# Finer stretches where a full attention hands over to a windowed one, and first loads from two queues

## The chip, the cores and the metric

One core of a Trainium2 chip runs the whole kernel. The metric is the device time of one execution in microseconds (us), lower is better. The engines are called here by the names of the profile: PE (TensorE), DVE (VectorE), ACT (ScalarE), POOL (GpSimd) and SP (SyncE, which here only issues DMAs).

## What is computed

The input x has 8 sequences of 512 tokens and 128 channels, all in fp32. The reference, cut to its frame:

```python
x = L0_attn_hidden_states                      # (8, 512, 128)
x = layernorm(x + attn(x, Wq, Wk, Wv, Wo))     # 8 heads of 32 over 2 KV heads, rope on 8 of 32, out * silu(gate), then Wo
def ffn(x):
    for l in range(2):                         # two layers
        # windowed attention: 8 heads of 64, windows of 64 tokens that look one window back,
        # normalised and rotated q and k, softmax, wo, residual
        # then layernorm, a * gelu(g) with 341 hidden units, residual
        ...
    return x
x = layernorm(x + ffn(x))
```

## The kernel before

There are two parts, each written as one program per engine. Semaphores alone order the engines. `Signal.at(n, k)` gives the count that stands for "k of batch n are done"; SP adds a starting count to each of these semaphores before anything else (L221 and L1029).

**Part one, `global_attention`** (L103). `over_batches` (L205) runs `head` for batch 0, then `batch` 8 times (the middle six in a loop), then `drain` for batch 7. `head` is the way in: PE turns the first input over (`piece` "xT", L365), multiplies it with the q, k and v weights (L369) and with the gate weights (L371), and turns q and k (L378). ACT reads each of these results out of PSUM (`read_piece`, L578 to L590; its `tanh` for the gate is L584). DVE rotates (L722 to L725), splits numbers in a high and a low part for exact products (L732, L738, L740) and forms the gate (L747). POOL copies two parts (L270, L275). In `batch` the engines interleave the scores and maxima of one batch with the remains of the batch before and the way in of the next.

Before `head`, PE waits for 7 loads together and for POOL's five fills (L335 and L336), ACT for the fills (L700), and DVE for the loads, for `xtok` (the whole input once more, 2 MB, L231) and for the fills (L704 to L706). SP issues all loads, in the order of L223 to L231, then those of part two (`early.load`: xpos, mask, the first layer's weights, L1031, L1032, L1022 to L1025), then that of the next batch's input (L248).

`drain` (PE L546, ACT L685, DVE L844, POOL L321) is the end of batch 7: the last exponentials, the weighted sums of the second KV group (`weighted`, L412 and L415), reciprocals and gates (L755, L759), POOL's product (`gated`, L282), the output projection (L423), residual and statistics (L766, L771, L774), the inverse deviation on POOL (`deviation`, L295 and L298), `normalise` (L779), the turning of the result (L430) and ACT's two copies of it into `xs` (`keep_result`, L682 and L683), which part two reads.

**Part two, `windowed_ffn`** (L871), runs per layer a windowed attention over tiles of 128 tokens (`over_tiles`, L989: 32 tiles per layer, the first 8 written out, then a loop), and then the feed-forward part. A tile is pipelined over several steps: step t handles projection and rotation of tile t, the scores of tile t-2, the division of tile t-3, and so on. The step of each engine, in the order of its work, where (k) means tile t-k:

- PE (L1297): turn keys (2) L1231; q and k projection (0) L1199; scores (2) L1243 and L1253; turn probabilities (4 and 3) L1269; output projection (5) L1294; v projection (0) L1210; turn queries (1) L1220; weighted sum (4) L1281.
- ACT (L1457): copies of kT (2) L1436, qT (2) L1430, v (1) L1425; squares (0) L1419; copies of oT (5) and pT (4 and 3) L1450; exponentials (2) L1443.
- DVE (L1569): sums of squares (1) L1534; reciprocals and division (3) L1554, L1560; maxima and biases (2) L1539, L1548; residual (5); rotation (0) L1527 to L1529.
- POOL (L1136): add keys (2) L1127; clamp (2) L1110; copy of the input tile (0) L1103; inverse norm (2) L1115; scale keys (2) L1134; add queries (1) L1121.

**What joins the two.** In layer 0 `over_tiles` is a generator: it gives control back after each of the first 8 steps (L994 to L998). `advance(program)` (L98) runs it to the next such place. So the order of work at the join is written out by hand in the four `drain` functions: between two pieces of part one stands a whole step of part two, and whatever is left of part two follows at the end. As an example, the order on DVE before:

```python
for half in range(2):
    reciprocals(n, rden_chain, 1, half)
gates(n, p, rden_chain, 1)
advance(following_part)     # step 2
residual(n, norm, HEAD_BANK)
statistics(norm)
advance(following_part)     # step 3
normalise(n, norm)
```

On PE the rest of part two starts only when ACT has copied the result of batch 7 (L566), because the bank that held it is that of the weighted sum of part two.

## Time and profile before

| | |
|---|---|
| three runs | 1157.68, 1159.63 (median), 1161.04 us |
| the profiled execution | 1157.34 us |
| its span, first to last instruction | 1155.5 us |
| of the execution outside the span | 1.8 us |
| mean granted clock of PE | 0.979 of full speed |

Times in the rows are microseconds from the start of the span, unless ns is written. A row of the timeline gives start, length, engine, line, operation, output <- inputs and how many instructions it merges (their lengths together); in square brackets it has the idle time of the engine before it and what ended that. "issue" is time in which nothing that the profile shows was waited for. The first full attention takes the first 409 us or so, the join lies between about 392 and 445.

### The profile page before, as it was taken

Reading aid. Unit: us, or ns where it says so; the run is one execution under the profiler, and the core shown is the slowest. Engines: PE = TensorE matmul, PEld = TensorE weight load, DVE = VectorE, ACT = ScalarE, POOL = GpSimd, SP = SyncE. Lnnn points to the kernel's source line nnn. Section 1 sums busy time; section 2 is a strip of 40 time slices with the busy share of each in tenths; the row PEclk is TensorE's granted clock in tenths of the full one; section 3 lists DMA queues with packets and bytes.
Section 4 is the critical chain, followed back from the end, with each engine's and each line's share of the span. In section 5 each row is a group of like instructions: output and inputs, shape, how many; then the busy total and the mean of one; then the engine's idle time right before and its main releaser. Section 6 shows DMA issues by size and latency. Waiting matters only on the chain.

```text
span 1155.5 us, 28201 instructions
## 1 busy us (share of the span) xinstructions
PE 1037.2 (90%) x8896; PEld 624.2 (54%) x8896; DVE 901.2 (78%) x1416; ACT 787.0 (68%) x2012; POOL 591.2 (51%) x541
## 2 busy tenths in 40 slices
PE   4899999999998969999999979986999999997995
PEld 2445455454553336666666665433666666666442
DVE  2658778778785687999999965656999999995785
ACT  3555665666665458999999974226999999996344
POOL 4001101011010377999999952118899999993222
PEclk9999999999999999999999999998999999998998
DMA  6000000000000011111111101010111111110001
GB/s 176 1 10 2 10 10 0 9 9 0 9 1 1 1 47 23 35 29 36 27 36 27 35 20 40 1 28 19 31 38 27 36 27 36 27 30 17 0 28 47
DMA packets 62066, 28.63 MB, mean 25 GB/s; under 512 B 41098, under 2 KB 52148, under 8 KB 62004
## 3 DMA queue, kind: packets, MB, share of 16 engines
q1 hardware_dynamic: 62004, 27.86, 11.3%
q8 instruction: 33, 0.54, 0.2%
q14 instruction: 29, 0.24, 0.1%
HBM read 8.82 MB, written 2.10 MB: 9 GB/s over the span
## 4 chain that ended last, share of the span: by engine, by line
PE 50%; issue 17%; DVE 16%; POOL 7%; ACT 4%; DMA 3%; SPq 1%; DVEq 1%; POOLq 1%; ACTq 0%
PE ps_b L1199 6%; PE ps_b L1347 6%; PE ps_a L412 5%; PE ps_a L391 4%; PE ps_a L415 4%; PE ps_a L402 4%; PE ps_b L1356 4%; PE ps_b L1269 3%; DVE b_ss L1534 3%; PE ps_b L1253 3%; PE ps_b L1294 3%; POOL b_qk L1134 3%; DVE a_nmax L712 3%; PE ps_a L378 2%; DVE b_rc L1527 2%
## 5 line engine op out<-in xcount | busy, mean ns | idle before, releaser
L1443 ACT ACTIVATE b_probs<-ps_b,b_bias,b_rn 128x128 f32<-128x128 f32 x512 | 226.4, 465 | 19.1 <-DVE b_bias L1548 19.1
L712 DVE TENSOR_REDUCE a_nmax<-ps_a 128x2 fp32r<-128x1024 f32 x128 | 156.1, 1219 | 83.6 <-PE ps_a L391 69.1
L600 ACT ACTIVATE a_probs<-ps_a 128x512 f32<-128x512 f32 x256 | 145.0, 601 | 98.3 <-PE ps_a L402 97.1
L1115 POOL TENSOR_TENSOR b_rn<-b_rn,b_mhalf 128x16 f32<-128x16 f32 x64 | 187.2, 2925 | 0.7 <-POOL b_rn L1110 0.7
L1560 DVE TENSOR_TENSOR b_probs<-b_probs,b_rden 128x512 f32<-128x512 f32 x128 | 145.4, 1175 | 2.2
L282 POOL TENSOR_TENSOR a_og<-a_outs,a_rden 128x512 f32<-128x512 f32 x16 | 20.4, 1277 | 245.1 <-DVE a_rden L759 245.1
L1199 PE MATMUL ps_b<-b_wqkv,b_hT 128*128 128x512 f32 x256 | 127.1, 621 | 5.4 <-DVE b_rs L1529 5.4
L1121 POOL TENSOR_TENSOR b_qk<-b_rc,b_rs 128x512 f32<-128x512 f32 x64 | 81.4, 1272 | 64.4 <-DVE b_rs L1529 64.3
L402 PE MATMUL ps_a<-a_qT,a_kT 97*128 97x512 f32 x256 | 108.6, 465 | 4.1 <-ACT a_probs L600 3.2
L1443 ACT ACTIVATION_READ_ACCUMULATOR b_probs<-ps_b,b_bias,b_rn 128x1 f32 x512 | 108.3, 211 | 0.0
L1127 POOL TENSOR_TENSOR b_qk<-b_rc,b_rs 128x512 f32<-128x512 f32 x64 | 107.0, 1672 | 0.0
L391 PE MATMUL ps_a<-a_kT,a_qT 96*128 96x512 f32 x256 | 90.8, 436 | 10.3 <-DVE a_nmax L712 8.8
L1347 PE MATMUL ps_b<-c_hg,c_w 128*128 128x512 f32 (+1 forms) x192 | 90.4, 595 | 4.1 <-issue 3.1
L1539 DVE TENSOR_REDUCE b_nmax<-ps_b 128x8 f32<-128x1024 f32 x64 | 77.6, 1213 | 19.5 <-PE ps_b L1253 19.2
L1450 ACT COPY b_pT<-ps_b 128x512 f32<-128x512 f32 x128 | 69.4, 590 | 30.6 <-PE ps_b L1269 30.5
L1419 ACT ACTIVATE b_sq<-ps_b 128x1024 f32<-128x1024 f32 x64 | 65.8, 1027 | 31.5 <-PE ps_b L1199 29.0
L1527 DVE TENSOR_TENSOR b_rc<-ps_b,b_tab 128x1024 f32<-128x1024 f32 x64 | 78.3, 1224 | 10.1 <-ACT b_sq L1419 8.5
L1485 ACT ACTIVATE c_gelu<-ps_b,c_cols 128x512 f32<-128x512 f32 (+1 forms) x48 | 32.9, 686 | 73.7 <-PE ps_b L1347 62.4
L1231 PE MATMUL ps_b<-ident_sb,b_qk 128*128 128x128 f32 x256 | 42.5, 290 | 41.2 <-POOL b_qk L1134 38.7
L1534 DVE TENSOR_REDUCE b_ss<-b_sq 128x16 f32<-128x1024 f32 x64 | 77.3, 1208 | 0.0
L402 PEld LDWEIGHTS ps_a<-a_qT,a_kT 97*128 97x128 f32 x256 | 47.4, 190 | 53.8 <-ACT a_probs L600 25.1
L1269 PE MATMUL ps_b<-ident_sb,b_probs 128*128 128x128 f32 x512 | 72.1, 284 | 4.6 <-DVE b_probs L1560 4.6
(122 smaller groups left out, 2259.8 us busy)
## 6 DMA issues: line engine op xcount, KB each, us to landing
b_vmix<-b_v SPq DMA_DIRECT2D x128, 128.0 KB, 2.3
a_qT<-a_nmax SPq DMA_DIRECT2D x256, 0.5 KB, 2.0
a_xstage<-in_x SPq DMA_DIRECT2D x8, 256.0 KB, 2.8
out_x<-xtok SPq DMA_DIRECT2D x8, 256.0 KB, 2.3
b_wqkv<-in_wqkv SPq DMA_DIRECT2D x2, 768.0 KB, 5.9
c_w<-in_w SPq DMA_DIRECT2D x2, 341.0 KB
b_xpos<-in_xpos SPq DMA_DIRECT2D x1, 512.0 KB, 7.3
b_wo<-in_lwo SPq DMA_DIRECT2D x2, 256.0 KB, 5.9
```

Source lines behind the costliest of these rows:

```text
L391: last = pe.matmul(ps[:, S_BANK + t, :], queries, kT[p][0:SPLIT, h // G, :], start=True, stop=True)
L402: pe.matmul(ps[:, ST_BANK + i % NST, :], kT[p][0:SPLIT + 1, h // G, t * P:(t + 1) * P], qT[0:SPLIT + 1, h, :], start=True, stop=True).then ...
L600: act.activation(probs[:, h // G, h % G, t, :], ps[:, ST_BANK + i % NST, :], ACT.Exp, scale=SM_SCALE).then_inc(exp_ready.sem, 1)
L712: dve.tensor_reduce(nmax[:, h, 2 * half:2 * half + 2], ps[:, S_BANK:S_BANK + 2, :], AX_X, ALU.max, negate=True).then_inc(max_ready.sem, 1)
L1115: pool.tensor_tensor(rn[:, t, :], rn[:, t, :], mhalf[:], ALU.pow).then_inc(rn_link.sem, 1)
L1127: pool.tensor_tensor(qk[:, p, 1, :], rc[:, p, 1, :], rs[:, p, 1, :], ALU.add).then_inc(k_link.sem, 1)
L1199: last = pe.matmul(ps[:, QK_BANK + j, :], hT[:, t, :], wqkv[:, j * INNER:(j + 1) * INNER], start=True, stop=True)
L1269: last = pe.transpose(x_bank(f"p{r}")[:, a * P:(a + 1) * P], probs[:, t % 2, r * PAIRS + a, :], ident[:])
L1347: pe.matmul(ps[0:m, up_bank(n, i, a), :], w1[:, a * HID + i * P:a * HID + i * P + m], hg[:, n % 2], start=True, stop=True).then_inc(up_don ...
L1443: act.activation(probs[:, t % 2, e, :], ps[:, S_BANK + r, a * P:(a + 1) * P], ACT.Exp, scale=rn[:, t, h:h + 1], bias=bias[:, t % 2, e:e + ...
L1534: dve.tensor_reduce(ss[:, t, :], sq[:, t % 2, :].rearrange("p (h d) -> p h d", d=LD), AX_X, ALU.add).then_inc(ss_ready.sem, 1)
L1560: dve.tensor_tensor(x, x, rden[:, t % 2, heads, :].to_broadcast([P, PAIRS, P]), ALU.mult).then_inc(p_ready[r].sem, 1)
```

## The change

Three things are changed.

**The start.** The loads of the q, k and v weights (L225 to L227) move from SP's queue to ACT's, where they are the first things that ACT does. The identity and these three get semaphores of their own. PE waits at first for the identity alone, then before the first "qkv" piece for its weights, and before the first "gate" piece for the other three loads and POOL's fills. DVE waits at first only for those three loads; it waits for `xtok` at the end of `head`. ACT waits for one of POOL's fills instead of five, and then does one small Tanh (128x32, into a buffer that is overwritten later) ahead of its first copy.

**The stretches.** A step of part two gives control back twice where it did once: on PE ahead of the weighted sum (4) and at its end, on ACT ahead of the exponentials and at the end, on DVE behind the division and at the end, on POOL ahead of "add queries" and at the end.

**The order in the four drains**, in steps of part two (2a is the first stretch of step 2, 2b its second):

| engine | before | after |
|---|---|---|
| PE | step 0, sums 0 1 2, step 1, sum 3, step 2, out_project, step 3, turn_result, wait for xs, rest | step 0, sums 0 1, step 1, sums 2 3, step 2, out_project, step 3, turn_result, 4a, wait for xs, rest |
| ACT | steps 0 1, keep dens and outs, steps 2 3, keep_result, rest | steps 0 1, keep dens and outs, steps 2 3, 4a, keep_result, rest |
| DVE | gates 0, steps 0 1, reciprocals and gates 1, step 2, residual and statistics, step 3, normalise and copy, rest | gates 0, steps 0 1, 2a, reciprocals and gates 1, 2b, residual and statistics, 3a, normalise and copy, rest |
| POOL | step 0, gated 0, steps 1 2, gated 1, step 3, deviation, rest | step 0, clear, 1a, gated 0, 1b, step 2, 3a, gated 1, 3b, deviation, rest |

`clear` (L1092, two fills) stands before step 1 in both. The diff, cut to what is told here:

```diff
-def advance(program):
-    next(program, None)
+def advance(program, stretches=1):
+    for _ in range(stretches):
+        next(program, None)
...
-        sp.dma_start(ident[:], io["ident"]).then_inc(consts_in, 16)
-        sp.dma_start(wqkv[:, 0:H * D], io["wq"][:, 0:H * D]).then_inc(consts_in, 16)
-        sp.dma_start(wqkv[:, H * D:NQK], io["wk"]).then_inc(consts_in, 16)
-        sp.dma_start(wqkv[:, NQK:NQKV], io["wv"]).then_inc(consts_in, 16)
+        sp.dma_start(ident[:], io["ident"]).then_inc(ident_in, 16)
...
-    CONSTS = 7 * 16
+    CONSTS = 3 * 16
...
         def drain(n, p):                      # gpsimd
-            advance(following_part)
+            advance(following_part, 3)
             gated(n, 0)
-            advance(following_part)
-            advance(following_part)
+            advance(following_part, 4)
             gated(n, 1)
             advance(following_part)
             deviation(n)
...
-        pe.wait_ge(consts_in, CONSTS)
-        pe.wait_ge(consts_set, SETS)
+        pe.wait_ge(ident_in, 16)
...
+                if name == ("qkv", 0):
+                    pe.wait_ge(wqkv_in, 3 * 16)
+                if name == ("gate", 0):
+                    pe.wait_ge(consts_in, CONSTS)
+                    pe.wait_ge(consts_set, SETS)
...
+            advance(following_part, 2)        # tensor
+            weighted(n, p, 1, 0, HEAD_BANK)
+            weighted(n, p, 1, 1, HEAD_BANK)
+            pe.wait_ge(xs_ready.sem, xs_ready.at(n - 1, 2))
+            advance(following_part, 2)
+            weighted(n, p, 1, 2, HEAD_BANK)
+            weighted(n, p, 1, 3, HEAD_BANK)
+            pe.wait_ge(outs_ready.sem, outs_ready.at(n, 2 * KV))
+            advance(following_part, 2)
+            out_project(n, HEAD_BANK)
+            advance(following_part, 2)
+            turn_result(n, HEAD_BANK)
             advance(following_part)
...
-            advance(following_part)           # scalar
-            advance(following_part)
+            advance(following_part, 4)
             keep(n, 1, dens, HEAD_BANK)
             keep(n, 1, outs, O_BANK)
-            advance(following_part)
-            advance(following_part)
+            advance(following_part, 5)
             keep_result(n, HEAD_BANK)
...
-        act.wait_ge(consts_set, SETS)
+        act.dma_start(wqkv[:, 0:H * D], io["wq"][:, 0:H * D]).then_inc(wqkv_in, 16)
+        act.dma_start(wqkv[:, H * D:NQK], io["wk"]).then_inc(wqkv_in, 16)
+        act.dma_start(wqkv[:, NQK:NQKV], io["wv"]).then_inc(wqkv_in, 16)
+        act.wait_ge(consts_set, 1)
+        act.activation(tanh[:, 0:D], ones32[:], ACT.Tanh)
...
         dve.wait_ge(consts_in, CONSTS)
-        dve.wait_ge(xtok_in, 16)
-        dve.wait_ge(consts_set, SETS)
...
+            dve.wait_ge(xtok_in, 16)          # end of head
...
-            advance(following_part)           # drain, ahead of reciprocals of group 1
-            advance(following_part)
+            advance(following_part, 5)
```

The yields that the steps of part two get stand where "The stretches" says.

## Rows read from the trace of the kernel before

**Rows 1.** The page: busy time of each engine.

```profile
PE 1037.2 (90%) x8896; PEld 624.2 (54%) x8896; DVE 901.2 (78%) x1416; ACT 787.0 (68%) x2012; POOL 591.2 (51%) x541
```

**Rows 2.** Busy time by stretch: stretch, length, engines (instructions), PE clock, DMA share, GB/s.

```profile
414.00:445.00 31.00, 20.33 (x173) 12.38 (x171) 22.91 (x39) 18.37 (x60) 23.77 (x21) 0.83 0.08 18
440.00:540.00 100.00, 94.35 (x1177) 66.17 (x1169) 93.92 (x130) 91.58 (x277) 88.90 (x69) 1.00 0.14 33
```

**Rows 3.** Timeline of the start.

```profile
1.97 0.45 SPq L223 DMA_DIRECT2D a_xstage<-in_x  x1
7.82 1.11 PE L365 MATMUL ps_a<-ident_sb,a_xstage 128*128 128x128 f32 x4 [7.82 <-DMA a_wo<-in_wo]
...
9.02 1.28 ACT L578 ACT_TABLE_LOAD   x1 [9.02 <-PE ps_a L365]
10.32 0.59 ACT L578 COPY a_xT<-ps_a 128x512 f32<-128x512 f32 x1
...
15.86 0.48 ACT L581 COPY a_qkv<-ps_a 128x384 f32<-128x384 f32 x1 [0.18 <-PE ps_a L369]
...
16.83 0.49 DVE L722 TENSOR_TENSOR a_rot<-a_qkv,a_rope 128x320 f32<-128x320 f32 x1 [16.83 <-DMA xtok<-in_x]
```

**Rows 4.** DMA issues of the first microseconds: size, us from issue to landing.

```profile
a_xstage<-in_x SPq DMA_DIRECT2D x1, 256.0 KB, 2.8
ident_sb<-in_ident SPq DMA_DIRECT2D x1, 64.0 KB, 2.5
...
xtok<-in_x SPq DMA_DIRECT2D x1, 0.5 KB, 10.6
```

**Rows 5.** The same, of the second batch's input, issued at 15.7.

```profile
a_xstage<-in_x SPq DMA_DIRECT2D x1, 256.0 KB, 6.8
```

**Rows 6.** Groups on ACT: the table load of the first attention.

```profile
L578 ACT ACT_TABLE_LOAD x1 | 1.3, 1283 | 9.0 <-PE ps_a L365 9.0
```

**Rows 7.** Timeline of the join, up to the second "turn keys".

```profile
408.50 0.59 ACT L606 COPY a_outs<-ps_a 128x512 f32<-128x512 f32 x1
...
413.13 1.21 DVE L1534 TENSOR_REDUCE b_ss<-b_sq 128x16 f32<-128x1024 f32 x1
413.42 1.26 POOL L282 TENSOR_TENSOR a_og<-a_outs,a_rden 128x512 f32<-128x512 f32 x1 [3.76 <-DVE a_rden L759]
...
414.74 2.05 PE L423 MATMUL ps_a<-a_wo,a_og 128*128 128x128 f32 x16 [0.51 <-POOL a_og L282]
...
415.86 1.21 DVE L1527 TENSOR_TENSOR b_rc<-ps_b,b_tab 128x1024 f32<-128x1024 f32 x1
...
419.91 0.38 DVE L774 BATCH_NORM_AGGREGATE a_mv<-a_stats 128x2 f32<-128x6 f32 x4
...
420.52 0.63 PE L1231 MATMUL ps_b<-ident_sb,b_qk 128*128 128x128 f32 x4 [3.73 <-POOL b_qk L1134]
```

**Rows 8.** Timeline of the join, from the division of tile 0 to the third tile's exponentials.

```profile
421.54 1.29 DVE L1560 TENSOR_TENSOR b_probs<-b_probs,b_rden 128x512 f32<-128x512 f32 x2
...
425.81 1.23 DVE L1539 TENSOR_REDUCE b_nmax<-ps_b 128x8 f32<-128x1024 f32 x1 [2.98 <-PE ps_b L1253]
...
429.49 3.01 DVE L779 TENSOR_SCALAR a_y<-a_y,a_mv,a_rstd 128x128 f32<-128x128 f32 x4
...
432.56 1.11 PE L430 MATMUL ps_a<-ident_sb,a_y 128*128 128x128 f32 x4 [4.91 <-DVE a_y L779]
...
434.95 1.12 PE L1231 MATMUL ps_b<-ident_sb,b_qk 128*128 128x128 f32 x4 [1.27 <-ACT xs L683]
...
435.86 3.11 PE L1199 MATMUL ps_b<-b_wqkv,b_hT 128*128 128x512 f32 x4
...
441.76 0.47 ACT L1443 ACTIVATE b_probs<-ps_b,b_bias,b_rn 128x128 f32<-128x128 f32 x1
```

**Rows 9.** Timeline: `normalise` of the batch before.

```profile
387.55 1.11 DVE L779 TENSOR_SCALAR a_y<-a_y,a_mv,a_rstd 128x128 f32<-128x128 f32 x4 [0.57 <-POOL a_rstd L298]
```

**Rows 10.** A short stretch of the join, columns as in rows 2.

```profile
436.00:438.00 2.00, 2.00 (x4) 0.87 (x3) 0.00 (x0) 1.56 (x3) 2.00 (x1) 0.50 0.00 0
```

**Rows 11.** Timeline of PE in the loop of part two.

```profile
494.92 1.88 PE L1199 MATMUL ps_b<-b_wqkv,b_hT 128*128 128x512 f32 x4
```

**Rows 12.** The page: the inverse norm; busy, mean ns of one, idle before and its releaser.

```profile
L1115 POOL TENSOR_TENSOR b_rn<-b_rn,b_mhalf 128x16 f32<-128x16 f32 x64 | 187.2, 2925 | 0.7 <-POOL b_rn L1110 0.7
```

**Rows 13.** Groups on ACT from 440 to 640: busy, mean ns, idle before.

```profile
L1450 ACT COPY b_pT<-ps_b 128x512 f32<-128x512 f32 x48 | 25.8, 589 | 7.1 <-PE ps_b L1269 7.1
L1419 ACT ACTIVATE b_sq<-ps_b 128x1024 f32<-128x1024 f32 x25 | 25.7, 1027 | 5.2 <-PE ps_b L1199 4.2
```

More of the change, by code:

```diff
@@ L177, in global_attention @@
     mhalf = sb("a_mhalf", [P, TT])
+    ident_in = sems.enter_context(nc.semaphore("ident_in"))
+    wqkv_in = sems.enter_context(nc.semaphore("wqkv_in"))
     consts_in = sems.enter_context(nc.semaphore("consts_in"))
@@ L554, in drain @@
             pe.wait_ge(outs_ready.sem, outs_ready.at(n, 1))
-            advance(following_part)
-            for t in range(TT - 1):
-                weighted(n, p, 1, t, HEAD_BANK)
-            pe.wait_ge(xs_ready.sem, xs_ready.at(n - 1, 2))
-            advance(following_part)
-            weighted(n, p, 1, TT - 1, HEAD_BANK)
-            pe.wait_ge(outs_ready.sem, outs_ready.at(n, 2 * KV))
-            advance(following_part)
-            out_project(n, HEAD_BANK)
-            advance(following_part)
-            turn_result(n, HEAD_BANK)
+            advance(following_part, 2)
[10 more added lines that the diff above has]
+            turn_result(n, HEAD_BANK)
+            advance(following_part)
             pe.wait_ge(xs_ready.sem, xs_ready.at(n, 2))
@@ L689, in drain @@
             keep(n, 0, outs, O_BANK)
-            advance(following_part)
-            advance(following_part)
+            advance(following_part, 4)
             keep(n, 1, dens, HEAD_BANK)
             keep(n, 1, outs, O_BANK)
-            advance(following_part)
-            advance(following_part)
+            advance(following_part, 5)
             keep_result(n, HEAD_BANK)
@@ L849, in drain @@
             gates(n, p, rden_chain, 0)
-            advance(following_part)
-            advance(following_part)
+            advance(following_part, 5)
             for half in range(2):
@@ L994, in over_tiles @@
         for i in range(2 * TT):
-            step(l * B + i // TT, i // TT, i % TT, lambda lag, i=i: lag <= i)
+            for _ in step(l * B + i // TT, i // TT, i % TT, lambda lag, i=i: lag <= i):
+                if l == 0:
+                    yield
             between(i)
-            if l == 0:
-                yield
         with engine.Fori(0, B - 2) as m:
             for t in range(TT):
-                step(m + (l * B + 2), m + 2, t, lambda lag: True)
+                for _ in step(m + (l * B + 2), m + 2, t, lambda lag: True):
+                    pass
         for i in range(OUT_LAG):
-            step(l * B + (B + i // TT), B + i // TT, i % TT, lambda lag, i=i: lag > i)
+            for _ in step(l * B + (B + i // TT), B + i // TT, i % TT, lambda lag, i=i: lag > i):
+                pass
             between(i - OUT_LAG)
@@ L1048, in step @@
                 mix_v(*back(n, t, MIX_LAG))
+            yield
         for l in range(LAYERS):
@@ L1146, in step @@
                 scale_keys(*back(n, t, KADD_LAG))
+            yield
             if there(QADD_LAG):
                 add_queries(*back(n, t, QADD_LAG))
+            yield
         def scales(n):
@@ L1312, in step @@
                 turn_q(*back(n, t, Q_LAG), there)
+            yield
             if there(PV_LAG):
                 weighted(*back(n, t, PV_LAG))
+            yield
         def turn_h(n, b):
@@ L1470, in step @@
                     keep_pT(*back(n, t, P_LAG[r]), r)
+            yield
             if there(EXP_LAG):
@@ L1473, in step @@
                 exponentials(*back(n, t, EXP_LAG), 0)
+            yield
         def scale_h(n):
@@ L1575, in step @@
                 divide(*back(n, t, DIV_LAG), 0)
+            yield
             if there(MAX_LAG):
@@ L1583, in step @@
                 rotate(*back(n, t, ROT_LAG))
+            yield
         def statistics(n):
```

## The prediction

> **What bounds the kernel now.** I read the page first: PE is busy 90% of the span and no engine is idle for long [rows 1], so the sum of work says little about a change that only moves waits. Second, the busy time by stretch. In the loop of part two (440 to 540) all four compute engines are busy at 89 to 94%; at the join (414 to 445) PE is busy for 20.3 of 31 us, DVE for 22.9, ACT for 18.4, and PE's mean clock is 0.83 [rows 2]. So the join is bound by an order of work, not by an engine. Third, the timeline of the start, where DVE does nothing until 16.83 [rows 3]. Those two places are the ones that the change touches. A microsecond saved at either should reach the end undiminished as long as the stretches behind it are chains of their own: nothing in them waits for a fixed time, and their loads are issued long before use.
>
> **The start, step by step.** PE's first work begins at 7.82, when the last of the seven loads (wo) lands, though the input was issued at 1.97 and takes 2.8 us, so it is there at 4.8; the identity takes 2.5 [rows 3, 4]. SP issues it about half a microsecond later, so it lands at about 5.0. After the change PE begins at 5.05 (I take 5.1, for the 192 KB of weights that travel beside): **2.7 us** earlier. ACT's q, k and v weights are issued before SP's first load and, by the same 2.5 us, are there first. The three loads and the fills that "gate" needs are due only behind four "qkv" pieces and are covered by them.
>
> ACT's table load takes 1.28 us, between PE's turned input and ACT's copy of it, at 9.02 [rows 3]. There is one in all of the first attention [rows 6]. Asked for by the small Tanh it happens while ACT has nothing to do before 6.2: **1.3 us** gone. The three issues ahead of it cost ACT some 1.4 us (0.45 each, as SP's [rows 3]) and the load ends by about 4. Behind the load the copy begins at 10.32, 0.02 us after its end at 10.30, so nothing else goes with it [rows 3]. The Trainium skill ("ScalarE: Activation LUTs", What ACT_TABLE_LOAD costs) gives 1283 ns for the load and 1380 ns for a drain with it, 2.66 us in total; by that the start would gain 1.4 us more, but the trace has no drain here, and I go by the row.
>
> DVE begins at 16.83, released by xtok, while the last "qkv" copy ends at 16.34 [rows 3]. The wait for xtok moves to the end of `head`, over 6 us later on DVE, and xtok, which takes 10.6 us to land [rows 4] and is issued earlier now, is there by then, so it costs nothing: **0.5 us** more. From PE's beginning to the end of the last copy it is 8.5 us, and 7.2 without the table load. DVE would begin at 5.1 + 7.2 + 0.05 = 12.3 to 12.4, which is 4.5 us earlier. What comes next is the same chain (rotate, split, POOL's copies, PE's turning), and the next input, issued at 15.7 with 6.8 us to land [rows 5], is issued earlier too and held nobody up before. I take **4.2**, for a little crowding on the queues. The bounds: 5.0 at most (the issue gaps close fully); at least 0.3, if the first input took the 6.8 us of the crowded load [rows 5] and not 2.8. The second is far off, since the queues carry little before 5 us; I hold 3.0 for the low end that I believe.
>
> **The join, step by step**, against the old times.
>
> 1. PE puts the projection of tile 1 ahead of the third weighted sum, 1.8 us earlier. Squares and rotation of tile 1 follow, and DVE has its sum (1.21 us) done before `outs` is there at 409.1, where DVE waited. Before, this sum stood at 413.13, in front of tile 0's maxima [rows 7]. **Maxima, bias, exponentials of tile 0 and the rotation of tile 2 come 1.2 us earlier.**
> 2. POOL does the keys of tile 1 before its product for the output projection. The chain add, clamp, copy, inverse norm (2.93 [rows 12]), scale ends at about 414.5 by the lengths of the trace; so the product (1.26) begins at 414.5, not 413.42, and out_project at 415.85, not 414.74 [rows 7]. **A loss of 1.1 us** for the residual. DVE is at its rotation, which began at 415.86 before [rows 7], until about 417.1 anyway, and out_project ends at 417.9: residual at 417.9, not 418.2.
> 3. In return "turn keys" of tile 1 finds its keys ready right behind out_project, at 417.9; before it waited for POOL until 420.52, after 3.7 us of idle PE [rows 7]. The scores of tile 1 are done by about 421.5 (before 425.8).
> 4. DVE: statistics to 420.1 (before 420.3 [rows 7]), sum of tile 2 to 421.5, division of tile 0. The division took 1.29 us for both halves [rows 8]; beside POOL's adds it can take twice that. I take 423.5. Then `normalise`, which before came after maxima 1 and rotation 3, at 429.49. It took 3.01 us there [rows 8] and 1.11 in the batch before, when POOL did nothing [rows 9]; now POOL ends its add of tile 2 at about 423.3 and goes on with tiny operands. I take 1.4: to 424.9. The Trainium skill ("SBUF — State Buffer", Who interferes with whom) says that DVE and POOL lock a pair of ports for a whole instruction, and that who comes first blocks the other. By that rule an unlucky order would give the 3.01 again, 1.6 us later, which I keep in the range.
> 5. The result is turned at 425.0 (before 432.56 [rows 8]). The maxima of tile 1 begin at 425.4 (before 425.81), so rotation 3 ends at 429.3. **This is the new limit**: the projection of tile 4 needs it. Projection 4 starts at 429.4, where before it was held by ACT's two copies of the result and began at 435.86 [rows 8]: 6.5 us. Scaled keys of tile 2 are due from POOL at 428.0 and don't hold it.
> 6. ACT now copies the result only behind 4a. Its exponentials of tile 1 end at 430.4; then three copies (0.6 each), squares (1.03) and two pT copies (0.59 each) [rows 13], then the two copies of the result, 1.2 us, which were laid over a pause and now are on a busy engine: 435.6 for the exponentials of tile 2, against 441.76 [rows 8]. **6.1 us.** From there on ACT, DVE and PE run at over 91% [rows 2], and the gain stays as it is.
> 7. The clock. Between 436 and 438 PE was granted 0.50, the lower of its levels, 1.2 GHz, after it had been idle from about 428 to 432.5, and projection 4 took 3.11 us [rows 8, 10], where it takes 1.88 at full clock [rows 11]. After the change PE is idle from about 425.6 to 428. If the clock falls again, "turn probabilities" and so pT come later and the exponentials start at about 436.7: 5.0 us. If it holds, 6.1. I take **5.7**. The ends are 3.1 (step 4's 1.6 us and the clock both lost, and a little more) and 7.7 (all 6.5 of step 5 kept, and 1.2 of clock).
>
> **The sum.** 4.2 + 5.7 = 9.9 us. The profiled execution took 1157.34, 1.8 over its span, and lies 0.2% under the median of the three runs. From it: 1147.4; from the median: 1149.7. I take 1148.5. With the ends, 3.0 + 3.1 and 5.0 + 7.7, the run is between 1144.6 and 1153.5. A measurement of this kernel can tell about 0.3%, 3.5 us, from no change.
>
> **The rivals.**
>
> - **Only the start counts (10%).** Behind the join the loop has its own chain: if the pipeline of the first tiles is held by POOL (inverse norm 2.93, two adds, scale per tile) and not by PE, the 5.7 are given back by step 6. Against it: POOL is at 89% in the loop, the least of the four [rows 2], and its keys come before the rotation in step 5. Time 1159.6 or 1157.3 less 4.2, about 1154.5.
> - **Only the join counts (6%).** The first input lands at 7 to 8 as the second one would [rows 5], because two queues compete. Then PE starts no earlier and only table load and xtok are won, 1.8 us: 1148.5 + 2.4 = 1151; with these lost as well 1153.
> - **Tanh first brings another table, slower (4%).** Now one load serves copies, Tanh and Exp [rows 6]. The table is chosen at the first activation that needs one. If a Tanh chooses a table without Exp, each of the 16 gate Tanhs (two per batch) stands between Exps and costs two loads, 32 x 1.28 = 41 us on ACT. ACT has pauses in the first attention, so perhaps half is hidden: +20 - 9.9, about 1169. It decides from some 8 loads on the path on. The Trainium skill ("ScalarE: Activation LUTs", Table sets: the hidden batching unit) lists Tanh both in the set of Exp and in one of Sigmoid, so the choice exists; it changes no number here.
> - **Nothing that can be told (6%).** The join's 1.1 us of step 2 and a port lock in step 4 hit the path together, a slower clock phase elsewhere eats the rest: 1156 to 1160.
>
> **How the numbers follow.** The forecast has 74%. Its bounds give 1144.6 to 1153.5; the two rivals with one gain reach 1155. I give 1144 to 1154.5, which leaves out the nearly unchanged and the slow case and the far part of the one with the start alone. Faster by over 0.3%: the forecast, most of the next two: 0.88. Same: 0.08. Slower: 0.04.
>
> **What would show it.** At the start: PE's first matmul at 5.1, a table load before it, DVE's first instruction at 12.4. At the join: "turn keys" 1 right behind out_project at (start of the join shifted by 4.2) 417.9, normalise before the maxima of tile 1, projection 4 6 to 6.5 us nearer to the end of the first attention, its exponentials 5 to 6 us. I am wrong if ACT has more than four table loads, if PE still starts after 7, or if the distance from one projection to the next behind tile 4 is over 8.7 us for several tiles.

## The result, and the profile after

The changed kernel takes 1147.8 us in the median of four runs (1146.88 to 1149.76), the kernel before 1160.34 on the same chip (1157.68 to 1161.38). The ratio is 0.9903, with a 95% interval of 0.9884 to 0.9921: 11.3 us less, give or take 2.2 (the two medians alone lie 12.5 apart). Set beside it once more, in a later series, it gave 0.990 (0.9881 to 0.9918). The forecast was 1148.5, with 74% on its case; the range was 1144 to 1154.5.

The profiled execution has a span of 1146.3 us where it was 1155.5. To see where the 9.2 us come from I cut each trace at two events that every version has: ACT's last copy of `outs` (the row at 408.50 in [rows 7]), and PE's projection of tile 13. Each number is a start in a timeline or a difference of two.

| us | start to last copy of outs | from there to projection 13 | from there to the end | span |
|---|---|---|---|---|
| before | 408.50 | 103.22 | 643.8 | 1155.5 |
| changed | 406.05 | 97.58 | 642.7 | 1146.3 |
| changed, traced a second time | 403.95 | 97.78 | 644.4 | 1146.1 |

The middle column is the join, and both traces agree on it: 5.6 and 5.4 us. The first column is the start, 2.5 us in one trace and 4.6 in the other. The last holds nothing that was changed; over the traces of this kernel and of the runs below it moves between 639.5 and 645.1.

The runs below add traces of the same two pieces. In eight traces with the new start (one without the small Tanh) the copy of outs begins at 403.95 to 406.53, 405.4 in the mean; in three with the old start at 408.50 to 409.93, 409.0 in the mean: 3.6 us. The distance to projection 13 is 97.4 to 97.8 in five traces with the join of the changed kernel and 98.7 in a sixth, and 103.2, 103.2 and 104.3 in three with the old join, so a single trace of a join can be off by 1 us.

The times show 11.3 us and the traces 9.2. Part of it is the trace of before, whose execution (1157.34) was 3 us under the median of 1160.34; whether the rest is more than chance stays open. The mean granted clock of whole executions is 0.978 to 0.982 in the nine of the changed kernel and 0.974 to 0.976 in the seven of run 1, which has the old join.

**The start.** The timeline of the changed kernel, for comparison with [rows 3]:

```profile
2.12 1.28 ACT L707 ACT_TABLE_LOAD   x1 [2.12 <-issue]
...
3.42 0.23 ACT L707 ACTIVATE a_tanh<-a_ones 128x32 f32<-128x32 f32 x1
...
5.08 1.12 PE L363 MATMUL ps_a<-ident_sb,a_xstage 128*128 128x128 f32 x4 [5.08 <-DMA ident_sb<-in_ident]
6.23 0.58 ACT L583 COPY a_xT<-ps_a 128x512 f32<-128x512 f32 x1 [2.59 <-PE ps_a L363]
...
12.46 0.48 ACT L586 COPY a_qkv<-ps_a 128x384 f32<-128x384 f32 x1 [0.80 <-PE ps_a L367]
...
13.05 0.49 DVE L727 TENSOR_TENSOR a_rot<-a_qkv,a_rope 128x320 f32<-128x320 f32 x1 [13.05 <-ACT a_qkv L586]
```

PE starts at 5.08, 2.7 us earlier, released by the identity and no longer by wo. The table load lies at 2.12, in ACT's idle time. DVE starts at 13.05, released by the copy that it needs. The landing times answer to [rows 4] (KB, then us from issue to landing):

```profile
a_xstage<-in_x SPq DMA_DIRECT2D x1, 256.0 KB, 2.9
a_wqkv<-in_wq ACTq DMA_DIRECT2D x1, 128.0 KB, 2.1
ident_sb<-in_ident SPq DMA_DIRECT2D x1, 64.0 KB, 2.6
```

Two queues at once did not slow the first input: 2.9 us and not 2.8. Whether the second queue gains anything no run shows. On SP's queue, in the kernel before, the last of the q, k and v weights was issued at 3.96:

```profile
a_wqkv<-in_wv SPq DMA_DIRECT2D x1, 32.0 KB, 2.2
```

It was there at about 6.2. The changed kernel's first "qkv" matmul begins at 6.96, so by these rows the separate waits would give PE its early start with one queue too (an estimate). The second queue lets xtok be issued at 4.68 and not 6.11, which matters only while DVE waits for it early (run 10).

In the second trace DVE starts at 12.27 instead.

The program is the same; what differs is how soon the pace of the first matmuls doubles. ACT's copies of the four qkv pieces follow each other at 1.28 us throughout in the first trace, and at 1.28, 1.15 and 0.65 in the second. It looks like the step from the lower clock to the higher, but the granted clock reads 1.00 over all of these matmuls in both traces, so they don't show it. Behind them the granted clock does differ. Here are the two stretches 16 to 26 and 26 to 36, first of the changed kernel, then of its second trace (columns as in [rows 2]; the third from the end is PE's granted clock, where 1.00 is 2.4 GHz and 0.50 is 1.2 GHz):

```profile
16.00:26.00 10.00, 6.68 (x32) 5.55 (x32) 3.18 (x3) 4.46 (x8) 7.74 (x14) 0.67 0.41 136
26.00:36.00 10.00, 7.11 (x31) 5.26 (x30) 5.54 (x5) 3.24 (x6) 0.00 (x0) 0.83 0.05 0
```

```profile
16.00:26.00 10.00, 6.47 (x32) 5.14 (x32) 3.27 (x4) 4.36 (x8) 6.98 (x14) 0.83 0.43 141
26.00:36.00 10.00, 7.65 (x36) 5.28 (x36) 5.71 (x6) 4.67 (x9) 0.00 (x0) 1.00 0.06 0
```

The first has more time at the lower level, 1.2 GHz, in both. Its first maxima begin at 26.34, those of the second at 25.14 (29.50 before).

**The join.** Timeline of the changed kernel; the rows answer to [rows 7, 8]:

```profile
406.05 0.59 ACT L611 COPY a_outs<-ps_a 128x512 f32<-128x512 f32 x1
...
410.68 1.22 DVE L1553 TENSOR_REDUCE b_nmax<-ps_b 128x8 f32<-128x1024 f32 x1
...
411.86 1.26 POOL L282 TENSOR_TENSOR a_og<-a_outs,a_rden 128x512 f32<-128x512 f32 x1
411.93 1.21 DVE L1562 TENSOR_TENSOR b_bias<-b_nmax,b_rn 128x8 f32<-128x8 f32 x1
413.07 1.21 DVE L1541 TENSOR_TENSOR b_rc<-ps_b,b_tab 128x1024 f32<-128x1024 f32 x1
...
415.06 0.60 PE L1241 MATMUL ps_b<-ident_sb,b_qk 128*128 128x128 f32 x4
...
418.75 2.37 DVE L1574 TENSOR_TENSOR b_probs<-b_probs,b_rden 128x512 f32<-128x512 f32 x2
```

```profile
421.04 1.11 DVE L784 TENSOR_SCALAR a_y<-a_y,a_mv,a_rstd 128x128 f32<-128x128 f32 x4
...
422.20 0.66 PE L428 MATMUL ps_a<-ident_sb,a_y 128*128 128x128 f32 x4 [0.65 <-DVE a_y L784]
...
422.63 1.22 DVE L1553 TENSOR_REDUCE b_nmax<-ps_b 128x8 f32<-128x1024 f32 x1
...
425.68 1.09 PE L1241 MATMUL ps_b<-ident_sb,b_qk 128*128 128x128 f32 x4 [2.83 <-POOL b_qk L1142]
...
426.56 3.08 PE L1209 MATMUL ps_b<-b_wqkv,b_hT 128*128 128x512 f32 x4
...
432.44 0.59 ACT L687 COPY xs<-ps_a 64x512 f32<-64x512 f32 x1
433.05 0.58 ACT L688 COPY xs<-ps_a 64x512 f32<-64x512 f32 x1
...
433.65 0.46 ACT L1455 ACTIVATE b_probs<-ps_b,b_bias,b_rn 128x128 f32<-128x128 f32 x1
```

Projection 4 (L1209) begins 20.5 us after the copy of outs, where it was 27.4. The exponentials of tile 2 begin after 27.6, where it was 33.3. ACT copies the result only at 432.44, though it was turned at 422.9. Two stretches of the same length, each from a little behind the copy of outs on, show the work packed closer (before, then changed): ACT is busy for 21.4 us in place of 16.8, DVE for 27.6 in place of 23.1.

```profile
409.00:440.00 31.00, 20.42 (x168) 11.79 (x168) 23.05 (x36) 16.82 (x48) 24.10 (x21) 0.83 0.17 43
```

```profile
406.00:437.00 31.00, 24.46 (x222) 14.91 (x222) 27.55 (x41) 21.38 (x66) 25.77 (x23) 0.94 0.20 50
```

### The profile page after: what moved, and what is told of

Read it like the earlier page. It is cut to its first block, busy times and chain, and to the rows that moved or that the text cites. A ratio compares the mean times of both kernels' runs of the same rounds, so it can differ in the third digit from the quotient of the medians.

```text
span 1146.3 us, 28203 instructions
## 1 busy us (share of the span) xinstructions
PE 1037.2 (90%) x8896; PEld 624.8 (55%) x8896; DVE 902.2 (79%) x1416; ACT 787.2 (69%) x2013; POOL 590.2 (51%) x541
## 3 DMA queue, kind: packets, MB, share of 16 engines
q1 hardware_dynamic: 61572, 27.66, 11.2%
## 4 chain that ended last, share of the span: by engine, by line
PE 50%; issue 18%; DVE 16%; POOL 8%; ACT 4%; DMA 1%; DVEq 1%; POOLq 1%; SPq 0%; ACTq 0%
PE ps_b L1359 6%; PE ps_b L1209 5%; PE ps_a L410 5%; PE ps_a L389 4%; PE ps_a L413 4%; PE ps_a L400 4%; PE ps_b L1368 4%; DVE b_ss L1548 3%; PE ps_b L1279 3%; POOL b_qk L1142 3%; PE ps_b L1304 3%; DVE a_nmax L717 3%; PE ps_b L1263 3%; PE ps_a L376 2%; DVE b_rc L1541 2%
## 5 line engine op out<-in xcount | busy, mean ns | idle before, releaser
L1209 PE MATMUL ps_b<-b_wqkv,b_hT 128*128 128x512 f32 x256 | 127.0, 620 | 5.4 <-DVE b_rs L1543 5.4
```

The costliest lines, as they stand in the source:

```text
L1209: last = pe.matmul(ps[:, QK_BANK + j, :], hT[:, t, :], wqkv[:, j * INNER:(j + 1) * INNER], start=True, stop=True)
```

## The experiments

Distances written as +x are microseconds from the last copy of outs of the same trace. By them the joins compare, whatever happened before. The granted clock of PE differs from one execution to the next by a few short stretches at the lower level, and the times of one program lie up to 8.5 us apart (run 4: 1142.6 to 1151.13), so that for single parts the distances say more than the times. Each part was traced once, so the sizes of the parts are good to about 1 us, as the old join's 103.2 to 104.3 shows.

Runs 1 to 4 have four to seven executions each, run 11 five. Runs 5 to 10 have a single one, and their times can't carry the sizes of single parts: 1150.84, 1149.57, 1150.96 and 1145.92 for runs 5 to 8, beside 1157.91 of the kernel before; 1161.08 and 1149.22 for runs 9 and 10, beside 1162.05.

### 1. The start alone

The kernel before with the new loads, waits and early Tanh, and the old join: the first half of the diff.

> The start alone: the kernel before with the changed loads, waits and early Tanh, and the old join. Theory A (the gains of start and join add, and the start loses a part to PE's lower clock in the way in): DVE's first rotation at 13.0 to 13.1 against 16.8, the first copy of outs in the join 2.2 to 3.2 us earlier than before, the whole run 2.3 to 3.5 us shorter than before. Theory B (the start's gain is taken up by the loops and all of the 11 us comes from the join): under 1 us shorter than before.

1154.06 us against 1159.2 before, ratio 0.9957 (0.9939 to 0.9975): 5.0 us, give or take 2.1. DVE starts at 13.16, the copy of outs is at 406.53 (2.0 earlier), from there to projection 13 it is 103.18, as before. In its trace PE's clock fell as in the first trace of the changed kernel. The gain in the times is above what theory A had, though its lower end, 2.9, lies within it; the trace is just under it. B falls.

### 2. The join alone

The changed kernel with the start of before: the second half of the diff.

> The join alone: the changed kernel with the old start. Theory A: projection of tile 4 about 6.9 us and exponentials of tile 2 about 5.7 us earlier against the end of the first attention than before; the whole run 5.7 to 7 us shorter than before. Theory B: 10 us or more shorter. Theory C (most of the gain is the start's, the join's is absorbed behind it): under 3 us.

1151.85 us against 1159.2, ratio 0.9939 (0.9917 to 0.996): 7.1 us, give or take 2.5. Copy of outs at 408.56, as before; projection 4 at +20.5, exponentials of tile 2 at +27.6, projection 13 at +97.5. So the join is the same with and without the new start, and the two gains add up: 5.0 + 7.1 = 12.1, measured together 11.3. B and C fall.

### 3. ACT's copies of the result in its pause

```diff
-            advance(following_part, 5)        # scalar
+            advance(following_part, 3)
             keep_result(n, HEAD_BANK)
```

> The changed kernel with ACT's two copies of the result put between its stretches 3a and 3b, ahead of the exponentials of tile 1, where ACT waits 3.25 us now. Theory A (behind the join ACT's chain sets the pace, and the two copies stand on it): exponentials of tile 2 begin right behind the pT copies, 1.1 to 1.2 us earlier, and the distance from projection 5 to 6 falls from 9.6 to about 8.4 us; the whole run 1.2 us shorter than the changed kernel. Rival (PE and DVE set the pace, the copies are hidden): exponentials earlier, but projection 6 where it was, the run unchanged within 0.3 us.

```profile
422.26 0.58 ACT L687 COPY xs<-ps_a 64x512 f32<-64x512 f32 x1 [2.06 <-PE ps_a L428]
...
430.71 1.07 ACT L1462 COPY b_pT<-ps_b 128x512 f32<-128x512 f32 x2 [0.78 <-PE ps_b L1279]
431.68 0.47 ACT L1455 ACTIVATE b_probs<-ps_b,b_bias,b_rn 128x128 f32<-128x128 f32 x1
```

The copy of outs is at 405.42 here, so the exponentials of tile 2 stand at +26.26 (27.60 in the changed kernel). Projection 6 is at +37.46 instead of +38.78, projection 13 at +96.26 instead of +97.58: 1.3 us, and they stay (1.2 to 1.5 against the five traces of the unchanged join). The two copies themselves take 1.2. The distance from projection 5 to 6 fell from 9.6 to 8.5. Behind the join ACT's chain sets the pace. The time of the runs, 1148.91 (ratio 0.9911, 0.9876 to 0.9945), can't show 1.3 us.

### 4. PE kept busy in the way in of batch 0

```diff
                 if k == FIRST_TURN:
+                    for _ in range(6 if isinstance(n, int) and n == 0 else 0):
+                        pe.matmul(ps[:, TAIL_BANK, 0:NQKV], xT[p][:, 0:P], wqkv[:], start=True, stop=True)
                     pe.wait_ge(split_link.sem, split_link.at(n, split_link.per))
```

> The changed kernel with six more 384 column matmuls of the weights in the way in of batch 0, into a PSUM bank that is free then, while PE waits for the split of q and k (13.4 to 18.3). Their result is not used. Theory A (the start lost 1.4 us to the lower clock between 15.9 and 22.6 and again at 30): the 20 turnings take 2.3 to 2.6 us and not 4.47, the first maxima begin at 24.8 to 25.2 and not 26.3, and up to 1.4 us is won in all. Rival (the turnings are held by ACT's copies out of PSUM, one at a time): first maxima within 0.3 us of 26.3.

```profile
12.75 4.03 PE L374 MATMUL ps_a<-a_wqkv,a_xT 128*128 128x384 f32 x12
...
17.94 2.37 PE L378 MATMUL ps_a<-ident_sb,a_q 128*96 128x128 f32 x20 [1.16 <-POOL a_q L275]
...
23.85 1.22 DVE L719 TENSOR_REDUCE a_nmax<-ps_a 128x2 fp32r<-128x1024 f32 x1 [1.33 <-PE ps_a L391]
```

The profile counts each of these fp32 matmuls twice, so the six stand as x12. With the pause filled the granted clock stays at 1.00 from 16 to 24, where it was 0.50 from 16 to 22 in the first trace of the changed kernel. The 20 turnings take 2.37 us and not 4.47, and the first maxima begin at 23.85, 2.5 us before those of the changed kernel and 1.3 before its second trace. The copy of outs is at 402.81, 3.2 and 1.1 us earlier. Not all of it is the turnings': DVE's first rotation was at 12.68 here (13.05 and 12.27 there). From that rotation to the first maxima it is 11.2 us, against 13.3 and 12.9 in the two traces and 12.7 in the kernel before. So the lower clock behind the pause costs 1.7 to 2.1 us, more than the 1.4 expected, and the rival falls. At the join projection 4 took 3.72 us in this run, longer than in the others of this join, and projection 13 is at +98.7. Median 1144.18 against 1159.2, ratio 0.9888 (0.9846 to 0.9929); whether it beats the changed kernel the intervals don't tell.

### 5. POOL's product ahead of the keys of tile 1

```diff
-            advance(following_part, 4)        # gpsimd
+            advance(following_part, 3)
             gated(n, 1)
-            advance(following_part)
+            advance(following_part, 2)
```

> The changed kernel with POOL's order as it was before: the product for the output projection ahead of the keys of tile 1, all else changed. Theory A (the 1.1 us later product costs nothing net, because the keys of tile 1 then hold projection 3): distances from the first group's last copy of outs: product at +4.9 instead of +5.8, projection 3 at +11.5 or later instead of +9.57, scores and all behind it later, the exponentials of tile 2 at +28.5 to +29.5 instead of +27.6. Rival (the order on POOL matters little, DVE's normalise does it): exponentials of tile 2 within 0.4 of +27.6.

```profile
410.46 1.27 POOL L282 TENSOR_TENSOR a_og<-a_outs,a_rden 128x512 f32<-128x512 f32 x1 [4.76 <-DVE a_rden L764]
...
411.43 0.32 DVE L1562 TENSOR_TENSOR b_bias<-b_nmax,b_rn 128x8 f32<-128x8 f32 x1
...
417.57 0.88 PE L1241 MATMUL ps_b<-ident_sb,b_qk 128*128 128x128 f32 x4 [3.74 <-POOL b_qk L1142]
418.24 3.37 PE L1209 MATMUL ps_b<-b_wqkv,b_hT 128*128 128x512 f32 x4
```

Copy of outs at 405.54: the product at +4.9, projection 3 at +12.7 instead of +9.6 after 3.7 us of idle PE. Behind that pause the granted clock is 0.50 (418 to 420), and the projection takes 3.37 us against 1.96. The exponentials of tile 2 are at +29.65, projection 13 at +99.62. POOL's order is worth 2.0 us. Theory A holds, a little stronger than told.

### 6. normalise behind the maxima of tile 1

```diff
             statistics(norm)
-            advance(following_part)           # vector, drain
+            advance(following_part, 2)
             normalise(n, norm)
```

> The changed kernel with DVE's normalise behind the maxima of tile 1 and rotation 3, as before, all else changed. Theory A (normalise first is what lets ACT and PE through early, yet with 4a ahead of the result DVE's order decides little): normalise at +18.5 instead of +15.0, and since projection 4 no longer waits for the result, projection 4 and the exponentials of tile 2 are within 0.7 of +20.5 and +27.6; PE may idle before the turned result. Rival (step 5 of the forecast holds as told): projection 4 comes 3 to 6 us later.

```profile
422.62 3.57 DVE L784 TENSOR_SCALAR a_y<-a_y,a_mv,a_rstd 128x128 f32<-128x128 f32 x4
423.36 1.27 POOL L1129 TENSOR_TENSOR b_qk<-b_rc,b_rs 128x512 f32<-128x512 f32 x1
424.58 1.27 POOL L1135 TENSOR_TENSOR b_qk<-b_rc,b_rs 128x512 f32<-128x512 f32 x1
426.24 1.12 PE L428 MATMUL ps_a<-ident_sb,a_y 128*128 128x128 f32 x4 [6.78 <-DVE a_y L784]
...
428.00 3.10 PE L1209 MATMUL ps_b<-b_wqkv,b_hT 128*128 128x512 f32 x4
```

Copy of outs at 403.95: projection 4 at +24.05 instead of +20.5, exponentials of tile 2 at +31.16, projection 13 at +101.14. The order on DVE is worth 3.6 us, the largest part of the join. My theory for this run fell, the rival, which is step 5 of the forecast, held. I had forgotten that PE meets turn_result before 4a, so that all of 4a stands behind the late normalise. And late it takes 3.57 us, beside two of POOL's adds, and not 1.11, and these 2.5 us are probably most of the 3.6. Its length follows the adds that run beside it: 1.11 with none (changed kernel), 2.12 with one (run 5, the add at 421.01), 3.01 and 3.57 with two (the kernel before, and here).

### 7. Without 4a ahead of the result

```diff
             turn_result(n, HEAD_BANK)
-            advance(following_part)           # tensor
...
-            advance(following_part, 5)        # scalar
+            advance(following_part, 4)
             keep_result(n, HEAD_BANK)
```

> The changed kernel without 4a ahead of the wait for the result, on PE, and with ACT's two copies behind the exponentials of tile 1 as before. Theory A (with normalise first the result is turned by +17, but ACT takes it only behind its exponentials of tile 1): the copies at +21.5 to +22.7, projection 4 at +23 to +23.6 instead of +20.5, exponentials of tile 2 at +29.5 to +30.5 instead of +27.6. Rival (the early turning alone is the gain): exponentials of tile 2 within 0.7 of +27.6.

```profile
427.73 0.59 ACT L686 COPY xs<-ps_a 64x512 f32<-64x512 f32 x1
428.34 0.58 ACT L687 COPY xs<-ps_a 64x512 f32<-64x512 f32 x1
428.98 1.12 PE L1240 MATMUL ps_b<-ident_sb,b_qk 128*128 128x128 f32 x4 [5.97 <-ACT xs L687]
429.88 3.62 PE L1208 MATMUL ps_b<-b_wqkv,b_hT 128*128 128x512 f32 x4
```

Copy of outs at 406.21: copies at +21.5, projection 4 at +23.7, exponentials of tile 2 at +30.8, projection 13 at +100.76. The exponentials are just past the range of theory A, and the rival falls. This part is worth 3.2 us, some of it the clock's: the granted clock is 0.50 from 426 to 434 here, and projection 4 takes 3.62 us against 3.08. The three parts of the join (2.0, 3.6, 3.2) add up to more than its 5.6. Each was measured by taking it out with the other two in place; what one is worth alone, and what PE's new order of sums and projection is worth (step 1), no run shows.

### 8. Without the small Tanh

```diff
-        act.wait_ge(consts_set, 1)
-        act.activation(tanh[:, 0:D], ones32[:], ACT.Tanh)
```

> The changed kernel without the small early Tanh. Expected by the row of before: table load of 1.28 us ahead of the first copy, first copy at 7.5 and DVE's rotation at 14.3 instead of 13.05, first maxima 1.3 us later than 26.3, give or take 0.8 us for PE's clock. Rival (ACT's drain costs as the skill's page says): 2.6 us later.

```profile
2.12 1.28 ACT L583 ACT_TABLE_LOAD   x1 [2.12 <-issue]
6.28 0.58 ACT L583 COPY a_xT<-ps_a 128x512 f32<-128x512 f32 x1 [2.87 <-PE ps_a L363]
```

Both expectations fell: the load is at 2.12 all the same. DVE's rotation is at 12.69 and the first maxima at 25.72, between those of the two traces of the changed kernel. The Tanh does nothing for the load. In the kernel before, the first copy had two waits, for the fills and for PE, and the load ahead of it was released by PE [rows 3]. My reading is that with two waits the table load takes one of them, and with one wait left the copy keeps it and the load is free. Run 9 tests it.

### 9. The kernel before without ACT's wait for the fills

```diff
-        act.wait_ge(consts_set, SETS)
```

> The kernel before without ACT's wait for POOL's five fills ahead of its first copy (the fills are covered by PE's wait), nothing else changed. Theory A (the table load carried one of the first copy's two waits, and with one wait left it goes free): table load at about 0.7, not 9.0, the first copy at 9.0 instead of 10.3, the last copy of a qkv piece 1.3 us earlier at about 15.1, but DVE's rotation still at about 16.8, released by xtok, and the first maxima within 0.6 of 29.5. Rival (the load stands at the first use whatever the waits): as before.

```profile
0.74 1.28 ACT L578 ACT_TABLE_LOAD   x1 [0.74 <-PEq L1758]
9.12 0.59 ACT L578 COPY a_xT<-ps_a 128x512 f32<-128x512 f32 x1 [7.10 <-PE ps_a L365]
```

```profile
16.62 0.49 DVE L721 TENSOR_TENSOR a_rot<-a_qkv,a_rope 128x320 f32<-128x320 f32 x1 [16.62 <-DMA xtok<-in_x]
```

The load goes to 0.74 and the copy comes at 9.12, as told. That is the step on which the reading of run 8 rests: one wait less, and the load no longer waits for PE. Which wait sits on which instruction the trace doesn't show. The last qkv copy is only 0.6 us earlier, at 15.28 and not 15.86, since the matmuls kept the slow pace (1.28 us per piece) to the end here. And nothing is won: DVE waits for xtok until 16.62, the first maxima are at 29.54. The table load was on a path that another wait covered.

### 10. The wait for xtok at the front again

```diff
         dve.wait_ge(consts_in, CONSTS)
+        dve.wait_ge(xtok_in, 16)
```

> The changed kernel with DVE's wait for xtok back at its front, all else changed. Theory A: PE and ACT as in the changed kernel, DVE's rotation released by xtok at 15.0 to 15.6 instead of 12.3 to 13.1, because xtok is issued 1.4 us earlier than before and took 10.6 us; so most of the start's gain hangs on this one wait (2.2 to 3 us of about 4). Rival (xtok lands early now, since nothing is ahead of it on SP's queue): rotation within 0.5 of 13.

```profile
15.32 0.49 DVE L728 TENSOR_TENSOR a_rot<-a_qkv,a_rope 128x320 f32<-128x320 f32 x1 [15.32 <-DMA xtok<-in_x]
```

DVE's rotation comes at 15.32, the first maxima at 28.13, 1.4 us before those of the kernel before and 1.8 to 3.0 behind the changed kernel's two traces. With this wait in place, the earlier loads and the free table load bring only what xtok's earlier issue brings. Theory A holds for the rotation; its 2.2 to 3 us for this wait came out as 1.8 to 3.0.

### 11. Copies moved, and PE kept busy at both places

Runs 3 and 4 together, and three matmuls (identity by weights) ahead of "turn keys" 2:

```diff
                 pe.wait_ge(kT_ready.sem, kT_ready.tile(n, t - 1, 1))
+            for _ in range(3 if isinstance(n, int) and n == 0 and t == 2 else 0):
+                pe.matmul(x_bank("k"), ident[:], wqkv[:, 0:INNER], start=True, stop=True)
             pe.wait_ge(k_link.sem, k_link.tile(n, t, 2))
```

> The changed kernel with the result's copies between 3a and 3b, six extra matmuls in the way in of batch 0, and three extra 512 column matmuls (identity by weights, into the bank that turn keys overwrites) on PE in its pause of 2.8 us before turn keys 2. Their results are not used. Theory A (clock and ACT's copies both cost): first maxima at about 23.9, projection 4 takes 1.9 us and not 3.1, exponentials of tile 2 at +25.2 to +26.3 from the copy of outs instead of +27.6, and the whole 3 to 5 us under the changed kernel. Rival (DVE's chain of maxima, bias, rotation holds ACT by then): exponentials of tile 2 no earlier than the +26.26 of the kernel with the copies moved alone.

The changed kernel itself ran beside it in the same series (no edit; the second trace of the table at the top):

> The changed kernel itself on the same chip, to set the kernel above beside it: 11 us, give or take 2, under the kernel before.

```profile
424.33 2.74 PE L1242 MATMUL ps_b<-b_wqkv,ident_sb 128*128 128x512 f32 x6
424.53 0.58 ACT L689 COPY xs<-ps_a 64x512 f32<-64x512 f32 x1 [2.05 <-PE ps_a L430]
...
428.16 1.96 PE L1211 MATMUL ps_b<-b_wqkv,b_hT 128*128 128x512 f32 x4 [0.28 <-DVE b_rs L1547]
```

The changed kernel came out at 1147.9 us, 11.6 under the kernel before by the ratio, as expected.

In the trace the granted clock is 1.00 from 420 to 432 and projection 4 takes 1.96 us, the exponentials of tile 2 are at +25.4 (copy of outs at 407.92) and projection 13 at +95.65, 1.9 us under the changed kernel. The first maxima begin at 23.4. But in the course of the first attention this execution lost what it had won there: its copy of outs is only at 407.92, though its first maxima are the earliest of all. The granted clock was lower on the way: 0.77 from 26 to 45 and 0.90 from 350 to 400, against 0.93 and 0.97 in run 4; why is open. Over five rounds the median is 1146.68, against 1147.9 of the changed kernel beside it (ratios to the kernel before 0.9875, 0.9854 to 0.9897, and 0.990, 0.9881 to 0.9918). The join is as theory A had it, and its rival falls; but the 3 to 5 us under the changed kernel, which theory A had for the whole, did not come: the medians are 1.2 apart. The join is shorter, the whole is not shown to be.

## Why the prediction was right, point by point

**The start, 4.2 us.** PE at 5.1: measured 5.08. DVE at 12.3 to 12.4: 13.05 and 12.27. At the first maxima the gain is 3.2 and 4.4, at the copy of outs 2.5 and 4.6. Over all traces it is 3.6 in the mean (the eight and three above). What I left out of the sum is the pace of PE: I took the 7.2 us from PE's beginning to the last copy as fixed, and they were 7.9 and 7.1, since the matmuls double their pace earlier or later. Behind DVE's rotation I took the chain as unchanged; it was 0.6 and 0.2 us longer (13.3 and 12.9 against 12.7). Run 4 shows the lower clock as a cause there; for the first matmuls no run isolates the cause.

**The sum.** I told 9.9 us less and it was 11.3, give or take 2.2. That the time itself came within 0.7 us of 1148.5 is partly luck: I subtracted from 1158.4, between the profiled execution and the median, and the kernel before then took 1160.34. A base that was 1.9 us too low and a gain that was 2.6 too small by the two medians covered each other.

**The table load, 1.3 us.** The load left the path, and the reason that I gave is not the one. I wrote that it is asked for early by the Tanh. Run 8 shows that the Tanh is idle, and run 9 that the load moves when the wait for the fills is taken away. The 1.3 and xtok's 0.5 were also not two separate gains. Runs 9 and 10 show that they are one: without moving the wait for xtok, the table load and most of the earlier loads bring nothing. The sum held since the change removes all of them. The load has no drain behind it in the changed kernel either, as I took it: it ends at 3.40 and the Tanh begins at 3.42.

**The join, step 1: 1.2 us earlier.** The maxima are 1.1 us earlier (+4.63, +5.76 before). The rotation is not: +7.02 against +7.36. The bias, a tiny instruction that takes 0.17 us alone and 0.43 in the kernel before, took 1.21, beside POOL's product, which had begun 0.07 us before it. It ends when POOL's instruction does: at 413.14, and the product at 413.12. So it does in run 5, where the product began earlier (411.75 and 411.73, a bias of 0.32 and the rotation 0.9 us earlier), and in the kernel before, beside POOL's add (415.94 and 415.91). The Trainium skill ("SBUF — State Buffer", Who interferes with whom) says that a DVE instruction with two inputs in SBUF contends with a POOL instruction that reads SBUF, and calls the shared ports an exclusive lock; the trace agrees. I had applied the rule to normalise and not here.

**Steps 2 and 3.** The product at +5.8 (told: +6.0), out_project +7.1, "turn keys" 1 right behind it at +9.0 (told: +9.4). As told, and run 5 shows the worth of the exchange: 1.1 us for the product buys 2.0.

**Step 4.** The division took 2.37 us beside POOL's add (1.29 before), as allowed for. normalise began at +15.0, as told, and took the 1.11 of [rows 9], beside which POOL had run a single copy of 0.29 us. The 3.01 that the rule threatened did not come here, where none of POOL's adds ran beside it; run 6 has it, with 3.57.

**Steps 5 to 7.** Projection 4 at +20.5 (told: +20.9), exponentials of tile 2 at +27.6 (told: +27.1 to +28.2). That rotation 3 is the new limit is only half of it. In the changed kernel PE waits for POOL's keys of tile 2 until 425.68 and the projection follows without a pause at 426.56, when rotation 3 has just ended (426.38): the two chains arrive together. Rotation 3 alone holds projection 4 in run 11, where PE's clock is up (0.28 us, released by DVE's b_rs).

The granted clock fell behind PE's pause of 2.8 us (0.61 from 425 to 427, 0.53 from 427 to 429) and projection 4 took 3.08 us, the less favourable of the two cases. For that case I had told 5.0 us and not 5.7, so the hit at 5.7 is partly luck: projection 4 came 0.4 us earlier than told, and the fall of the clock cost less than the 1.1 that I gave it (between runs 3 and 11 the exponentials of tile 2 differ by 0.8). ACT's two copies, which I counted against the change at 1.2 us, cost 1.3 (run 3). Of the 6.9 us that projection 4 had gained, 5.6 are left from the next exponentials on: the loop takes over the gain of its slowest chain, ACT's, and keeps it (+97.6 against +103.2 at projection 13). From projection 5 to 6 it is 9.6 us, over the 8.7 that I had named as a sign of being wrong, but at this one tile only (8.5 for the next); the copies of the result stand there.

**The rivals.** "Only the start" and "only the join" fall with runs 1 and 2. The table rival falls: there are still four table loads, and Exp and Tanh share one. What was not tried is a first activation from another table.

## What to carry to other kernels

Waits of one moment must be taken away together: the free table load of run 9 won nothing, since a bulk load that nobody needed yet was waited for beside it. Where two stages meet, cut the next stage's steps fine enough for its work to fill each wait of the old one, and ask at each place what another engine waits for next. Here that put the end of the old stage (normalise) ahead of the new stage's work on DVE, and new work (the keys of tile 1 on POOL, stretch 4a on PE and ACT) ahead of the end of the old one; each of the three was worth 2 to 3.6 us with the others in place. Compare such changes by distances inside the traces: the whole time can move by more than the gain when PE's clock falls in other places.

## What was not expected of the hardware

The table load stood behind the wait for PE (at 9.02) while the first copy had two waits, and at 0.74 when it had one; that the load takes over one of the two waits is my reading of it. The way in of batch 0 is sensitive to PE's pace: the same program had its first maxima at 26.34 and 25.14, and with PE kept busy in a pause of 5 us at 23.85. A DVE instruction of 8 columns took 1.21 us beside one of POOL and 0.17 alone, and ended with POOL's each time.
